# The last 1x1 mix of a two-layer block with channels on the partitions, y added by VectorE, ScalarE and GpSimd

### What is the reference?

```python
y   = x + conv3x3_depthwise_shared(groupnorm(x), l0_w) + l0_b
v   = groupnorm(y)
x1  = einsum("nchw,oc->nohw", v, conv1_w)            # 192 -> 48 channels
a   = x1[:, 0:16]   -> 1x1 mix with bias             # 16 rows
b   = x1[:, 16:32]  -> fractional Fourier transform, mixes of
                       magnitude and phase, transform back, abs
c   = x1[:, 32:48]  -> rfft2, mixes of magnitude and phase, irfft2
out = y + einsum("nchw,oc->nohw", concat([a, b, c]), conv2_w)   # 48 -> 192
```

### What does the change do?

The last mix takes its 48 rows with channels on the partitions. Sixteen of them are read from `x1_px`; the 32 that the transforms leave in `cat` are stored to DRAM (`c1_px`) in four parts and loaded back, each half of the pixels onto its own half of the partitions (`rows_out_and_in`). The transposes and their copies are gone. y is loaded again from `y_px` into the place of the image, 128 channels in `y_wide` and 64 in `y_narrow` (`y_back`). The mix has 16 steps of 2 x 512 pixels: two matmuls to 128 output channels, two to 64. VectorE adds PSUM and a constant of the channel to y for the 128 channels, ScalarE copies the sums of the 64 out of PSUM with the constant and GpSimd adds them to y. The output is stored after every two steps, and the second to fourth quarter of the next image are loaded after all stores have been issued. The first 16 rows come into `rows_o` through `load(x1_px, 0, C0)`.

```diff
         boxed = area[:, at_box:at_box + NBX].rearrange("p (j h) -> p j h", j=NBOX)
         STEPS, PX = 16, 512
         KEPT = 8
         at_s1 = STEPS * 2 * PX
         wide = area[:, 0:at_s1].rearrange("p (i s x) -> p i s x", s=2, x=PX)
         narrow = area[:, at_s1:at_s1 + KEPT * PX].rearrange("p (i x) -> p i x", x=PX)
+        rows_o = area[:, 0:STEPS * PX].rearrange("p (i x) -> p i x", x=PX)
+        pixels = image[:].rearrange("p c w -> p (c w)")
+        y_wide = pixels[:, 0:2 * STEPS * PX].rearrange("p (i s x) -> p i s x", s=2, x=PX)
+        y_narrow = pixels[:, 2 * STEPS * PX:3 * STEPS * PX].rearrange("p (i x) -> p i x", x=PX)
         early = area[:, at_f:at_f + CQ * W].rearrange("p (c w) -> p c w", w=W)
         assert CQ * W <= NWF + NHOP
         assert at_s1 + KEPT * PX <= at_cat + C1 * W
...
-        FINAL_BANK = (0, 2, 6)
+        FINAL_BANK = ((0, 2), (6, 3))
...
+            def y_back(n):
+                sp.wait_ge(cat_in[len(CATS) - 1], n * 16 + 16)
+                src = y_px[0:128].rearrange("c (s i x) -> c s i x", s=2, x=PX)
+                for i in range(0, STEPS, 8):
+                    for side in range(2):
+                        sp.dma_start(y_wide[:, i:i + 8, side, :], src[:, side, i:i + 8, :]).then_inc(S["y_in"], 16)
+                for i in range(0, STEPS, 4):
+                    for side in range(2):
+                        at_px = (side * STEPS + i) * PX
+                        sp.dma_start(y_narrow[64 * side:64 * side + 64, i:i + 4, :],
+                                     y_px[128:C, at_px:at_px + 4 * PX].rearrange("c (i x) -> c i x", x=PX)).then_inc(S["y_in"], 16)
+
+            def rows_out_and_in(n):
+                def store(b):
+                    c0, c1 = ROWS[b]
+                    sp.dma_start(c1_px[c0:c1].rearrange("c (h w) -> h c w", w=W), cat[:, c0:c1, :]).then_inc(rows_stored[b], 16)
+
+                def load(src, c0, c1):
+                    for side in range(2):
+                        at_px = side * STEPS * PX
+                        sp.dma_start(rows_o[64 * side + c0:64 * side + c1], src[c0:c1, at_px:at_px + STEPS * PX]
+                                     .rearrange("c (i x) -> c i x", x=PX)).then_inc(S["rows_in"], 16)
+
+                def load_back(b):
+                    sp.wait_ge(rows_stored[b], n * 16 + 16)
+                    load(c1_px, *ROWS[b])
+
+                sp.wait_ge(S["back_1"], n * 2 * PAIRS + PAIRS)
+                load(x1_px, 0, C0)
+                sp.wait_ge(S["abs_done"], n + 1)
+                store(0)
+                sp.wait_ge(S["back_copied"], n * PAIRS + 4)
+                store(1)
+                load_back(0)
+                sp.wait_ge(S["back_copied"], n * PAIRS + 7)
+                store(2)
+                load_back(1)
+                sp.wait_ge(S["back_copied"], n * PAIRS + 8)
+                store(3)
+                load_back(2)
+                load_back(3)
+
+            def out_steps(n, p):
+                sp.wait_ge(S["final_out"], n * STEPS + 2 * p + 2)
+                steps = slice(2 * p, 2 * p + 2)
+                dst = out_px[n].rearrange("c (s i x) -> c s i x", s=2, x=PX)
+                for side in range(2):
+                    sp.dma_start(dst[0:128, side, steps, :], y_wide[:, steps, side, :])\
+                        .then_inc(S["out_a0" if p < 3 else "out_a1" if p < 6 else "out_a2"], 16)
+                sp.wait_ge(S["added_out"], n * STEPS + 2 * p + 2)
+                for side in range(2):
+                    sp.dma_start(dst[128:C, side, steps, :], y_narrow[64 * side:64 * side + 64, steps, :])\
+                        .then_inc(S["out_b0" if p < 2 else "out_b1"], 16)
+
+            def x_in(n, q):
+                for i, c in enumerate(parts_of(q)):
+                    sp.dma_start(x_of(c.start, c.stop), x_v[n, :, c, :]).then_inc(loaded[q][i], 16)
+
             with sp.Fori(0, N - 1) as n:
                 y_out_and_in(n)
                 x1_out_and_in(n)
-                sp.wait_ge(S["back_copied"], n * PAIRS + PAIRS)
-                for i, c in enumerate(parts_of(0)):
-                    sp.dma_start(x_of(c.start, c.stop), x_v[n + 1, :, c, :]).then_inc(loaded[0][i], 16)
-                for third in range(3):
-                    sp.wait_ge(S["final_out"], n * NF + READY[third])
-                    done = [k for k, c in enumerate(ALL_PARTS) if third * C // 3 < c.stop <= (third + 1) * C // 3]
-                    for k in done:
-                        c = ALL_PARTS[k]
-                        sp.dma_start(out_v[n, :, c, :], image[:, c, :]).then_inc(stored[k // LOADS][k % LOADS], 16)
-                    for k in done:
-                        if k >= LOADS:
-                            c = ALL_PARTS[k]
-                            sp.wait_ge(stored[k // LOADS][k % LOADS], n * 16 + 16)
-                            sp.dma_start(image[:, c, :], x_v[n + 1, :, c, :]).then_inc(loaded[k // LOADS][k % LOADS], 16)
+                y_back(n)
+                rows_out_and_in(n)
+                x_in(n + 1, 0)
+                for p in range(STEPS // 2):
+                    out_steps(n, p)
+                sp.wait_ge(S["out_a1"], n * 96 + 96)
+                x_in(n + 1, 1)
+                sp.wait_ge(S["out_a2"], n * 64 + 64)
+                for i, c in enumerate(parts_of(2)):
+                    if i == 0:
+                        sp.wait_ge(S["out_b0"], n * 64 + 64)
+                    sp.dma_start(x_of(c.start, c.stop), x_v[n + 1, :, c, :]).then_inc(loaded[2][i], 16)
+                sp.wait_ge(S["out_b1"], n * 192 + 192)
+                x_in(n + 1, 3)
...
@@ -470,7 +513,6 @@
...
                 pe.wait_ge(S["centred"], n * G + g + 1)
-                if g >= 2:
-                    pe.wait_ge(S["y_out"], n * G + max(g - 2, 1))
+                if g >= 3:
+                    pe.wait_ge(S["y_out"], n * G + g - 2)
+                elif g == 1 and not (isinstance(n, int) and n == 0):
+                    pe.wait_ge(S["final_out"], n * STEPS)
+                    pe.wait_ge(S["added"], n * STEPS)
...
@@ -714,36 +758,24 @@
                     if u == 4:
...
-                pe.wait_ge(S["back_copied"], n * PAIRS + PAIRS)
-
-
-                pe.wait_ge(S["abs_done"], n + 1)
-                pe.wait_ge(cat_in[len(CATS) - 1], n * 16 + 16)
-                sides = cat.rearrange("p c (s w) -> p (c s) w", s=2)
-                for t in range(16):
-                    if t >= 4:
-                        pe.wait_ge(S["t_turned_act" if t % 2 == 0 else "t_turned_dve"], n * 8 + t // 2 - 1)
-                    for i in range(4):
-                        j = 4 * t + i
-                        last = turn(ps[0:T, 4 + t % 4, i * 128:(i + 1) * 128], sides[:, :, j], ident)
-                    last.then_inc(S["t_turned"], 1)
-                turned = work_r[:].rearrange("p a (b h) -> p (a b) h", h=128)
-                for u, (c, m, w, v) in enumerate(FINAL_UNITS):
-                    if u < 3:
-                        for name in ("t_turned_act", "t_turned_dve"):
-                            pe.wait_ge(S[name], n * 8 + (1, 2, 8)[u])
-                    if u >= 3:
-                        pe.wait_ge(S["final_out"], n * NF + u - 2)
-                    for bank in range(2):
-                        o = ps[:, FINAL_BANK[u % 3] + bank, 0:w * m].rearrange("p (c s w) -> p c s w", s=2, w=w // 2)
-                        for i in range(w // 2):
-                            last = mm(o[:, :, :, i], turned[0:T, (2 * v + bank) * (w // 2) + i, :],
-                                      blk_o[0:T, c:c + m, :], start=i == 0, stop=True, skip_group_check=True)
+                pe.wait_ge(S["rows_in"], n * 160 + 160)
+                for i in range(STEPS):
+                    if i >= 2:
+                        pe.wait_ge(S["final_out"], n * STEPS + i - 1)
+                        pe.wait_ge(S["added"], n * STEPS + i - 1)
+                    a, b = FINAL_BANK[i % 2]
+                    for side in range(2):
+                        rows = slice(64 * side, 64 * side + C1)
+                        mm(ps[:, a + side, :], w2c[rows, 0:128], rows_o[rows, i, :], start=True, stop=True)
+                    for side in range(2):
+                        rows = slice(64 * side, 64 * side + C1)
+                        last = mm(ps[64 * side:64 * side + 64, b, :], w2c[rows, 128:C], rows_o[rows, i, :],
+                                  start=True, stop=True, skip_group_check=True)
                     last.then_inc(S["final"], 1)
-                    if more and u == NF - 3:
+                    if more and i == STEPS - 2:
                         x_average(n + 1, 0)
-                    if more and u == NF - 1:
-                        x_variance(n + 1, 0)
+                if more:
+                    x_variance(n + 1, 0)
...
+                for i in range(STEPS):
+                    act.wait_ge(S["final"], n * STEPS + i + 1)
+                    if i >= 2:
```

(100 more changed lines are left out.)

2 lines of the change are left out of this document (removed).

### What does the profiler show before the change?

The page is one execution under the profiler, slowest core; times in us unless marked ns, Lnnn a source line. Parts: engine busy times, 40 slices in busy tenths (PEclk is TensorE's granted clock), DMA queues, the critical chain, the costliest instruction groups (busy, mean ns, idle before and its releaser), DMA issues.

```text
span 6090.9 us, 80275 instructions
## 1 busy us (share of the span) xinstructions
PE 5425.3 (89%) x27160; PEld 3996.2 (66%) x27160; DVE 3585.3 (59%) x6883; ACT 1854.0 (30%) x2880; POOL 782.2 (13%) x613
## 2 busy tenths in 40 slices
PE   7798897988979889798898988989899898998988
PEld 4584865848658486575856758567585674856747
DVE  7554575546755467464674655646556475564754
ACT  2321413224142241422314223242332423314232
POOL 0200302003020030200202002030120301203011
PEclk9899998999989999899998999999999999999989
DMA  8358093681936819267192762927629186291852
GB/s 201 100 149 225 22 268 85 162 212 26 266 83 169 205 32 264 79 184 190 48 257 70 203 171 69 247 59 212 162 75 246 54 217 157 81 245 49 222 151 83
DMA packets 1382049, 913.38 MB, mean 150 GB/s; under 512 B 31640, under 2 KB 1276904, under 8 KB 1375336
## 3 DMA queue, kind: packets, MB, share of 16 engines
q1 hardware_dynamic: 1381608, 907.70, 57.4%
HBM read 454.59 MB, written 452.98 MB: 149 GB/s over the span
## 4 chain that ended last, share of the span: by engine, by line
issue 86%; POOL 10%; PE 2%; POOLq 0%; DVE 0%; ACT 0%; DVEq 0%; ACTq 0%
POOL area L901 2%; POOL area L897 2%; POOL area L905 2%; POOL area L915 2%; POOL area L909 1%; POOL area L947 1%; PE ps L740 1%; PE ps L680 0%; PE ps L681 0%; PE ps L696 0%; PE ps L697 0%; PE ps L627 0%; PE ps L728 0%; PE ps L646 0%; POOLq L900 0%
## 5 line engine op out<-in xcount | busy, mean ns | idle before, releaser
L897 POOL TENSOR_TENSOR area<-area 128x512 f32<-128x512 f32 (+1 forms) x96 | 128.1, 1334 | 4422.9 <-ACT area L805 4422.9
L740 PE MATMUL ps<-blk_o,area 98*128 98x128 f32 x6144 | 692.4, 275 | 0.0
L740 PEld LDWEIGHTS ps<-blk_o,area 98*128 98x128 f32 x6144 | 688.6, 192 | 0.0
L498 PE MATMUL ps<-image,band 128*128 128x384 f32 x1536 | 629.1, 491 | 0.0
L500 PE MATMUL ps<-image,band 128*128 128x381 f32 x1536 | 616.8, 483 | 0.0
L499 PE MATMUL ps<-image,band 128*128 128x381 f32 x1536 | 616.8, 483 | 0.0
L1151 DVE COPY area<-ps 128x512 f32<-128x512 f32 x128 | 125.4, 1017 | 807.2 <-PE ps L596 807.2
L1106 DVE SCALAR_TENSOR_TENSOR image<-ps,rstd,image 128x768 f32<-128x768 f32 x384 | 387.9, 1010 | 323.6 <-PE ps L500 323.6
L1109 DVE BATCH_NORM_STATS2 yparts<-image 128x6 f32<-128x384 f32 x1024 | 522.4, 552 | 17.5
L1285 DVE TENSOR_TENSOR image<-image,ps 128x1024 f32<-128x1024 f32 x384 | 469.1, 1222 | 105.4 <-PE ps L740 82.6
L499 PEld LDWEIGHTS ps<-image,band 128*128 128x128 f32 x1536 | 292.1, 190 | 203.2
(11 more groups left out here) (186 smaller groups left out, 9002.8 us busy)
## 6 DMA issues: line engine op xcount, KB each, us to landing
y_px<-image SPq DMA_DIRECT2D x512, 384.0 KB, 5.1
out<-image SPq DMA_DIRECT2D x256, 768.0 KB, 7.5
image<-x SPq DMA_DIRECT2D x192, 768.0 KB, 9.3
area<-y_px SPq DMA_DIRECT2D x96, 1024.0 KB, 12.5
area<-y_px SPq DMA_DIRECT2D x128, 512.0 KB, 9.0
area<-x SPq DMA_DIRECT2D x64, 768.0 KB, 8.4
x_px<-area SPq DMA_DIRECT2D x224, 192.0 KB, 3.1
area<-x_px SPq DMA_DIRECT2D x256, 128.0 KB, 2.5
```

The lines of the kernel that those rows point to most:

```text
L498: mm(o, band[:, 1, :], x, start=True, stop=False)
L740: last = mm(o[:, :, :, i], turned[0:T, (2 * v + bank) * (w // 2) + i, :], blk_o[0:T, c:c + m, :], start=i == 0, stop=True, skip_group_chec ...
```

### How long did it take before?

| | |
|---|---|
| time, median of 3 runs | 6084.38 us (6083.7 to 6093.02) |
| the profiled execution: its time, its span | 6093.12 us, 6090.9 us |
| TensorE matmuls busy | 5425.3 us (89%) |
| VectorE busy | 3585.3 us (59%) |
| ScalarE busy | 1854.0 us (30%) |
| GpSimd busy | 782.2 us (13%) |
| moved by DMA | 913.38 MB, mean 150 GB/s |

### Did it help?

Run time went up by 10.8%.

With the change the kernel takes 6741.24 us (6735.4 to 6745.77) against 6084.04 us before, a ratio of 1.1084 with an interval of 1.1067 to 1.1102: 657 us more, 41 us in each of the 16 images. The profiled execution has a span of 6735.0 us and a mean granted TensorE clock of 0.839 (before 0.943).

What follows compares the result with a forecast made beforehand. Each image's end was taken as a chain paced by TensorE, 54.1 us; 8 + 16 x 2.35 + 2 = 48 us would save 6 us an image, 96 in all, giving 5995 us, range 5890 to 6150.

Steps and rivals of the forecast that it cites:

- a step of four matmuls: In the last mix: each of 16 steps takes 2.35 us, as in the first mix's eight steps.
- the estimate of the work: Last mix on TensorE: 16 steps of 2.35 us each, four matmuls over 512 pixels a step.
- The wait for the rows: Before the last mix: 8 us through DRAM, from a 3.1 us store, as much for the load, some 2 us of queue.
- The reload of y: During the transforms: reloading y, 12.6 MB, falls when the queue is idle and should cost nothing.
- VectorE, ScalarE and GpSimd kept up: In the last mix: VectorE needs 1.22 us a step and keeps up; ScalarE and GpSimd stay under it.
- the danger that the prediction named: Next image's second quarter, issued behind 12.6 MB of output: statistics could wait 12 us or more; slower had chance 0.28.
- its bad case: Output and next image's loads at 289 GB/s or less: 15.7 MB need 54 us, losing 5 us an image, 6165 us.

### Why was the prediction wrong?

The prediction said 5995 us, faster by 1.5%; the kernel became 10.8% slower.

**The main cause is the clock in the last mix.** The prediction took 2.35 us for a step of four matmuls from the first mix (channels of y to x1), whose matmuls use 64 or 128 rows of the array at mostly full clock (0.85 over those rows). The new mix uses 48 rows in each half. The granted clock falls from 1.00 to 0.50 within 4 us of the last copy of the transforms, while TensorE waits for the rows, and with 48 rows it does not come back while the mix lasts: a step took 3.9 us and the mix 61.2 us. With 16 rows of zero weights added, so that each half used 64 rows, and nothing else in the mix changed, the clock came back 3 to 6 us into the mix, the mix took 34.9 us and the kernel 6313 us instead of 6741. That is 428 of the 657 us. The wait is not needed for the fall: with the rows read early, so that the wait was 0.5 us, the clock fell at the same place in 11 of 16 images, at 48 rows and at 64 alike. In the kernel before it falls there too, 0.4 us after the last copy (0.53 from 3003.5 to 3007.0 us), but comes back during the transposes, before the mix. What the 48 rows decide is that it stays down. At 2.4 GHz the 48-row mix took 32.8 us, 2.05 us a step, so the estimate of the work was high, not low; the step that failed is the silent one, that matmuls of another form run at the clock of the row they were priced from. The Trainium skill (TensorE: Matmul & The Clock Gate, "What's actually happening") says that throttled is the default and activity releases it. The trace agrees for 64 and 128 rows; but 61.2 us of matmuls without a gap, at 48 rows, did not release it, so here being busy was not enough.

**The wait for the rows was put at 8 us and is 24.** It was priced as a store of 3.1 us, as much for a load, and some 2 us of queue. Both the store and the load were mis-sized: by the medians over the images the last store, of 128 KB, was down 12.7 us after the last copy, and the last rows 10.3 us after that. A load of rows runs as one packet of 32 KB for each row and half of the pixels, 3.8 us each (median), and a load of 16, 8 or 2 rows has no more than 16, 8 or 2 of them under way at once, about 7 GB/s each with 8 or 16. The last store was issued while such loads of the parts before it still ran. With all rows loaded early, one load for each half of the pixels, the wait was 0.5 us, and the kernel with 64 rows went from 6313 to 5969 us. That run also leaves out the stores, so what the store and the loads cost each by itself is not shown. The Trainium skill (DMA: Bandwidth & Descriptors, "Why a DMA increments its semaphore by 16 and not by 1", on how many engines) says that a DMA runs on the largest number of engines up to 16 that divides the sizes of the slowest dimension on both sides, which for these loads is the rows, and that they are the lowest-numbered ones. The trace agrees in this much, that a load of 16 rows had 16 packets running at once and a load of two rows two; which engines they were it does not show.

**The end of the chain grew by 7.6 us**, which the prediction left out: 9.8 us from the last wide matmul to the next image's first y became 17.3. Most of it is that the convolution begins later: its first matmul came 1.1 us after the last wide matmul before the change, and 7.0 us after it with the change (medians). It waits for ScalarE's first piece. Here are ScalarE's start on that piece and the convolution's first matmuls, first before and then after the change:

```profile
3056.37 0.94 ACT L760 ACTIVATE area<-area,nmean 128x768 f32<-128x768 f32 x1 [37.60 <-DVE dev L1052]
3057.36 0.91 PE L498 MATMUL ps<-area,band 128*128 128x384 f32 x2 [0.58 <-ACT area L760]
...
3383.05 1.28 ACT L792 ACT_TABLE_LOAD   x1 [1.86 <-issue]
3385.33 1.65 PE L543 MATMUL ps<-area,band 128*128 128x384 f32 x2 [4.44 <-ACT area L792]
```

ScalarE had been free for 37.6 us; now it copies sums to the last step, which ends with narrow matmuls (2.0 us at the low clock), and loads its table only then, 2.55 us after its last copy began. The convolution's first six matmuls, at the low clock, add another 2.0 us (4.2 instead of 2.2). VectorE's idle time before its first y (7.96 us in the image shown) is in part the turn of its loop, which is not what grew: before the last image, which lies outside the loop, the stretch took 5.3 us in the kernel before and 13.4 in the one after, some 4 us less in both. At full clock with 64 rows 14.5 us remained. No run changed this stretch by itself.

**What held.** The reload of y cost nothing that the trace shows: from the first transform to the last copy an image takes 140.7 us in both kernels. VectorE, ScalarE and GpSimd kept up: in the changed kernel VectorE waited for TensorE in each of the 256 steps. And the danger that the prediction named, the second quarter of the next image behind all the output, is real but smaller than feared: with the slow mix VectorE never waited for it; with 64 rows in the matmuls and the rows read early, where the mix is short, it waited 68.5 us in all, 4.6 us on average in the 15 images that have a next, where the prediction feared 12 us or more. Where the mix ran at the full clock, the output and the loads moved up to 330 to 350 GB/s beside it, more than the 289 GB/s that the prediction set as its bad case.

**The sum.** The parts of an image that grew are the wait (14.8 us), the mix (17.5), the end of the chain (7.6) and the convolution (1.6): 41.5 us by medians, and the 657 us measured are 41.1 an image. Without the wait and with the clock back the kernel was faster than before, 5969 us, a ratio of 0.9814; but that run works on rows that the transforms have not touched and stores none of them, so it bounds the gain and does not promise it. That this is near the 5995 us of the prediction is luck: the prediction had a wait of 8 us in its sum, and that run has almost none; its end of the chain, which the sum left out, is 4 us longer than before.

### What carries over to other kernels?

Price a matmul from a row of the same rows and columns of the array, and ask at which clock it enters: after a wait, 48 rows in each half stayed at 1.2 GHz for the whole stage, where zero weights up to 64 rows brought 2.4 GHz back, for no extra time at equal clock (32.8 us the mix at 2.4 GHz in both forms, 3.9 us a step at 1.2 GHz). A small piece that goes out to DRAM and back is priced by the slowest of its loads and by what lies ahead of it in the queue, not by the landing time of a well-spread transfer: rows that went one to a partition moved 7 GB/s each here, with 8 or 16 of them under way. Work that gives a shorter stage also brings its next wait forward, so look at which load comes after it.

### What did the runs show of the hardware?

- The clock at which the mix was entered stayed its clock in this kernel: the same 48-row mix, entered after 0.5 us of waiting, ran at 2.4 GHz from beginning to end in 5 of 16 images (32.8 us) and at 1.2 GHz in the other 11 (61.2 us), in one execution. Once it was running it neither lost the high clock nor won it back. The spread of that kernel's runs, 6183 to 6307 us, would fit another number of fallen images in each, which only the traced one shows: it took 6246 us, 277 more than the same kernel with 64 rows, or 25 us for each of the 11.
- Loads of 16 rows into 16 neighbouring partitions ran at some 110 to 120 GB/s with 16 packets under way, in packets of 32 KB (4.46 us, which is 118 GB/s) as well as of 2 KB (109 GB/s in the slices of the DMA view). With 8 rows under way a packet of 32 KB took 4.29 us, 61 GB/s in all, and two rows alone began with 2.27 us, 29 GB/s in all (medians of the run that sent only the last two rows through DRAM). So it is not a limit on all the loads together, since half as many were no faster each, and yet rows hinder each other, since two were; whether at the partitions, in the engines or in DRAM stays open. The y reload, over 128 partitions, moved 392 GB/s in the changed kernel (3170 to 3190 us).
